# Attention exponentials in PSUM, an output stored channel-major, and k and v in one projection

## The chip, the cores and the metric

The kernel runs on one core of a Trainium2 chip. The metric is device time in microseconds (us) of one execution. Five engines take part. PE multiplies matrices, DVE (VectorE) and ACT (ScalarE) work elementwise, POOL (GpSimd) here only issues gathers, and SP here only issues plain DMAs. SBUF is the on-chip memory with 128 partitions; PSUM is the small memory that PE writes into, eight banks of 512 float32 columns per partition.

## The reference

Four residual layers over 8 images of 64 x 64 tokens with 256 channels; `_gn` is a group norm without parameters. All numbers are float32.

```python
x = x + L0(_gn(x))   # deformable convolution: depthwise conv, layernorm, gelu -> 72 points per token, each
                     # a bilinear gather of a 32-channel group, weighted by a softmax mask, then w_out
x = x + L1(_gn(x))   # nearest of 1024 codes, replaced by the code
x = x + L2(_gn(x)):  # linear attention, 8 heads of 32 channels
    q, k, v = split(x @ w_qkv);  q = softmax(q over the head's channels) * scale;  k = softmax(k over tokens)
    context = k^T v  (per head);  out = (q context) @ w_out
x = x + L3(_gn(x)):
    x0, x1, x2 = (xf @ w_i + b_i for i in 1..3)         # one number per token
    sm = softmax(x0[:, None] * x1[None, :], axis=0)     # 4096 x 4096 per image
    gate = sigmoid(x2 @ sm);  out = gate * xf
```

## The kernel before

An image is 32 tiles of 128 tokens, or 8 blocks of 512. Activations are kept channel-major: partition = channel, two halves `h` of 128 channels. All engines run written-out programs, and each engine takes its instructions strictly in order; semaphores tie the engines together.

The work on three images overlaps. While POOL gathers for image b (`pair`, L654: per tile 72 gathers of 128 rows each into one of two slots of `gath`), DVE sums the gathered rows of the tile before (`sum_a`, `sum_b`, `sum_c`: a product with weights held in the PSUM bank `psW`, L1450, and a reduction, L1457, both in two halves). Beside that runs the *post* work, layers 1 to 3 of image b-1, and the *front* work, the table, norm and points of image b+1. The schedule gives each tile of gathers a fixed piece of the post and front work. The post stages are: the codebook (`vq`, 8 tiles of gathers), the maximum of k (`kmax`, 4), the projections and the context (`qkv`, 8), the output of layer 2 (`out`, 2), the three numbers per token (`pre`, 2) and layer 3's attention (`att`, 8). In the `att` stage the front work is `ln_a` to `ln_e`: the depthwise convolution (L1325), a layernorm and the points. The first image has only front work beside its gathers, the seventh (counted from 0) no front work beside its own, and the post work of that last image runs alone when all gathers are done.

POOL may start on a slot when the sum of the tile that used it is done (`samp_ready`).

The places that the change touches:

- `att_a`, `att_b` (ACT from L778, DVE from L1250, PE from L1006, SP from L586). For each tile of 128 tokens (a *quarter* of a block) ACT writes exp(x0 x1 - bound) over 4096 tokens in four pieces of 1024 columns into two SBUF buffers `ex` in turn (L788), with the sum as a by-product. DVE multiplies each piece by x2 and sums it (L1255, `tensor_tensor_reduce`, the trace's CUSTOM_DVE_ANT_0). Then follow five small instructions on 128 x 1 or 128 x 2 numbers, with one exp on ACT (L797) between them, that give the gate. PE transposes the normed tile and the tile itself to token-major (L1012, L1013), ACT copies one of them (L795), DVE forms gate * normed + x (L1277), and SP stores 128 x 256 numbers (L589).
- `project` and `qkv_c` (PE from L945): k, v and q of a tile in three products of 256 columns each, plus a one-row product that subtracts k's maximum. The context of a tile is four products into `psM`, which DVE adds to `ctxa` in SBUF (L1202).
- `pre_a`, `pre_b`: x0 and x2 as rows spread over all partitions by weights spread beforehand (`w13`), x1 by eight products with one column each into `psM` (L1229 adds the bias).
- `post_start` and `post_end`: the codebook and `w_qkv` of the next post image are loaded when `big_free` says that the last one is done.

Of the kernel before, what the change touches and what calls it, by code (L numbers as in the profile page):

```python
# [109 lines left out]
def build(nc, t, out):  # L110
# [14 lines left out]
    with ctx:  # L125
# [18 lines left out]
        wx = sb("wx", [P, 2048])  # L144
        w_qkv = wx[:, 0:CH * 3 * C].rearrange("p (h n) -> p h n", h=CH)
        ex = wx[:, :].rearrange("p (s n) -> p s n", s=2)
# [4 lines left out]
        w13 = sb("w13", [P, 2, CH, P])  # L151
# [3 lines left out]
        kmrow = sb("kmrow", [1, C])  # L155
# [16 lines left out]
        wout = sb("wout", [P, QT, NW])  # L172
# [20 lines left out]
        ke, vv = R3[:, C:2 * C], R3[:, 2 * C:3 * C]  # L193
        qe, qn = R3[:, 3 * C:4 * C], R3[:, 4 * C:5 * C]
        xs, outt = R3[:, C:2 * C], R3[:, 2 * C:3 * C]
# [14 lines left out]
        dn, dn2 = sb("dn", [P, 2, 4]), sb("dn2", [P, 2])  # L210
        rec, feat, gex, gate = (sb(k, [P, 1]) for k in ("rec", "feat", "gex", "gate"))
        gate1 = sb("gate1", [P, 1])
# [4 lines left out]
        ctxa = sb("ctxa", [P, CH, P + 1])  # L217
        cm = gt
        M = sb("M", [P, CH, C])
        xmn = sb("xmn", [P, 2, CHUNKS])  # L220
# [14 lines left out]
        def scores_of(q):  # L235
# [14 lines left out]
                       "vq_diag": 2, "km_red": 1, "q_sub": 1, "q_acc": 1, "o_upd": 1, "l_red": 1, "a_ttr": 2,  # L250
                       "a_out": 1, "xp_rel": 2, "tab_free": 2, "x1_free": 1, "off_stored": 1, "out_free": 1},
# [273 lines left out]
        def _(sp):  # L525
# [60 lines left out]
            def att_b(pi, s, q, par, i):  # L586
                m = (pi * CHUNKS + s) * QT + q
                sp.wait_ge(S["a_out"], m + 2)
                sp.dma_start(out[at(pi, 1), at(s * CHUNK + q * P), :].rearrange("b p c -> p (b c)"), outt)\  # L589
                    .then_inc(S["outst"], 16)  # L590
                sp.wait_ge(S["outst"], (m + 1) * 16)
                sp.sem_inc(S["out_free"], 1)
# [92 lines left out]
        def _(act):  # L685
# [42 lines left out]
            def kmax_end(pi):  # L728
                act.wait_ge(S["km_row"], pi + 1)
                act.activation(kmrow[:, :], psM[0:1, 0:C], ACT.Copy, scale=-1.0).then_inc(S["km_rowc"], 1)  # L730
# [15 lines left out]
            def qkv_b(pi, s, q, par):  # L746
# [4 lines left out]
                act.activation(vv, psP[:, 1, C:2 * C], ACT.Copy).then_inc(S["q_ev"], 1)  # L751
# [322 lines left out]
        def _(dve):  # L1074
# [453 lines left out]
```

## Time and profile before

| what | value |
|---|---|
| three runs | 24697.54, 24709.57 and 24722.51 us, median 24709.57 us |
| the profiled execution | 24692.97 us, span 24691.2 us |
| POOL busy | 17720.2 us, 72% of the span |
| DVE, ACT busy | 13111.3 us (53%), 3646.0 us (15%) |
| PE, weight loads busy | 8243.8 us (33%), 5771.5 us (23%) |
| chain that ended last, by engine | POOL 71%, issue 24%, PE 2%, DVE 1%, ACT 1% |
| the table of slices, POOL | 4 in the first slice, 7 in the next 37, then 1 and 0 |

The chain is followed back from the last instruction. "Issue" is time in which an engine waited for nothing that the profile shows. In the views by stretch a busy time is followed by the number of instructions in brackets, and the clock is the share of 2.4 GHz that was granted to PE.

### The profile page before, as it was taken

What the parts mean: (1) busy time and instruction counts of PE and PEld (TensorE: products, weight loads), DVE (VectorE), ACT (ScalarE), POOL (GpSimd) and SP (SyncE); (2) the same over time, 40 slices, a digit from 0 to 9 for tenths busy, and PEclk for the clock granted to TensorE, in tenths of its full rate; (3) what the DMA queues carried; (4) which work ended last, traced back from release to release, by engine and by line L of the source; (5) the groups of instructions that cost most, each with busy time, mean ns of one, the idle gap of its engine ahead of it and who ended that gap; (6) DMA issues with size and microseconds to landing.
All of it is one profiled execution on the core that took longest, in us unless ns stands there. A gap on an engine that the chain in (4) does not pass through costs nothing.

```text
span 24691.2 us, 136554 instructions
## 1 busy us (share of the span) xinstructions
PE 8243.8 (33%) x30664; PEld 5771.5 (23%) x30664; DVE 13111.3 (53%) x14606; ACT 3646.0 (15%) x7029; POOL 17720.2 (72%) x18436
## 2 busy tenths in 40 slices
PE   2002132531424224341334414243243423333054
PEld 2001121321313122231223213132131312222043
DVE  5434554457534675347644486445753467533554
ACT  1000000113001220103101130011300022000214
POOL 4777777777777777777777777777777777777710
PEclk6555566665766556665666657666575656656586
DMA  2222222232222222232222322223222222222211
GB/s 83 66 73 80 65 79 79 81 94 79 76 80 87 85 81 78 79 94 75 82 80 78 95 74 82 78 81 93 79 76 81 90 83 76 72 63 80 68 40 38
DMA packets 1064967, 1912.49 MB, mean 77 GB/s; under 512 B 328689, under 2 KB 567537, under 8 KB 1064562
## 3 DMA queue, kind: packets, MB, share of 16 engines
q0 software_dynamic: 589824, 1209.14, 17.7%
q1 hardware_dynamic: 474738, 699.17, 8.5%
q14 instruction: 300, 2.46, 0.0%
q8 instruction: 105, 1.72, 0.0%
HBM read 1582.98 MB, written 324.01 MB: 77 GB/s over the span
## 4 chain that ended last, share of the span: by engine, by line
POOL 71%; issue 24%; PE 2%; DVE 1%; ACT 1%; DMA 0%; POOLq 0%; SPq 0%; ACTq 0%; DVEq 0%
POOL gath L654 71%; PE psP L868 1%; PE psF L868 1%; PE psM L868 0%; ACT wx L788 0%; DVE i L1135 0%; DVE big L1128 0%; DVE m L1132 0%; PE psO L868 0%; ACT R L697 0%; DVE wx L1255 0%; DVE samp L1457 0%; POOLq L651 0%; ACT R L750 0%; SPq L532 0%
## 5 line engine op out<-in xcount | busy, mean ns | idle before, releaser
L654 POOL DMA_INDIRECT gath<-table,win x18432 | 17720.0, 961 | 5836.0 <-issue 5836.0
L1450 DVE TENSOR_TENSOR gath<-gath,psW 128x4608 f32<-128x4608 f32 x512 | 2532.7, 4947 | 6651.7 <-DMA gath<-table,win 6651.7
L1457 DVE TENSOR_REDUCE samp<-gath 128x128 f32<-128x4608 f32 x512 | 4065.4, 7940 | 3.2
L856 ACT ACTIVATE sT<-psS 128x256 f32<-128x256 f32 x256 | 98.1, 383 | 10160.9 <-PE psS L1059 10160.9
L788 ACT ACTIVATE wx<-big,nb,x1c 128x1024 f32<-128x1024 f32 x1024 | 1259.8, 1232 | 2044.3 <-DVE dn L1255 2017.4
L1255 DVE CUSTOM_DVE_ANT_0 wx<-wx,big 128x1024 f32<-128x1024 f32 x1024 | 1244.8, 1224 | 431.1 <-ACT wx L788 382.4
L868 PE MATMUL psF<-w_in,stg 128*128 128x256 f32 x4352 | 1294.2, 466 | 270.1 <-ACT stg L820 246.6
L1059 PE MATMUL psS<-cst,samp 128*128 128x128 f32 x512 | 144.6, 376 | 3469.2 <-DVE samp L1457 3468.4
L868 PE MATMUL psP<-wx,R 128*128 128x256 f32 x3072 | 1192.5, 546 | 152.9 <-ACT R L697 139.2
L868 PE MATMUL psM<-big 128*128 128x128 f32 x8192 | 1137.5, 306 | 168.5 <-DVE big L1147 168.5
L868 PEld LDWEIGHTS psM<-big 128*128 128x128 f32 x8192 | 1112.6, 221 | 258.6 <-DVE big L1147 197.0
L868 PEld LDWEIGHTS psF<-w_in,stg 128*128 128x128 f32 x4352 | 1025.4, 240 | 530.2 <-issue 300.4
L1012 PE MATMUL psP<-cst,R 128*128 128x128 f32 x512 | 218.6, 428 | 2293.7 <-DVE R L1277 2249.8
L868 PE MATMUL psO<-R,cst 128*128 128x128 f32 x512 | 170.8, 428 | 2323.1 <-DVE R L1140 2323.1
L1059 PEld LDWEIGHTS psS<-cst,samp 128*128 128x128 f32 x512 | 63.8, 174 | 3569.4 <-issue 3065.1
L868 PEld LDWEIGHTS psP<-wx,R 128*128 128x128 f32 x3072 | 781.2, 272 | 430.6 <-ACT R L697 157.3
L1305 DVE SCALAR_TENSOR_TENSOR R<-bin_bc,cst,psF 128x256 f32<-128x256 f32 x952 | 410.4, 476 | 864.8 <-PE psF L868 864.8
L868 PE MATMUL psP<-R,wx 128*128 128x512 f32 x512 | 365.2, 879 | 1467.9 <-DVE km L1165 1173.3
L976 PE MATMUL psO<-cst,R 128*128 128x128 f32 x512 | 146.4, 381 | 1886.4 <-DVE R L1199 1886.4
L697 ACT ACTIVATE R<-xp,nrmP 128x128 f32<-128x128 f32 (+1 forms) x1408 | 734.5, 571 | 270.7 <-PE psF L868 193.1
L1325 DVE SCALAR_TENSOR_TENSOR R<-pad,dwk,R 128x512 f32<-128x512 f32 x1024 | 683.7, 744 | 0.0
L868 PEld LDWEIGHTS psO<-R,cst 128*128 128x128 f32 x512 | 106.3, 259 | 2415.4 <-DVE R L1140 2415.4
(177 smaller groups left out, 13314.2 us busy)
## 6 DMA issues: line engine op xcount, KB each, us to landing
gath<-table,win POOLq DMA_INDIRECT x18432
xp<-x SPq DMA_DIRECT2D x384, 512.0 KB, 4.1
table<-R SPq DMA_DIRECT2D x238, 512.0 KB
x<-xp SPq DMA_DIRECT2D x128, 512.0 KB, 2.9
R<-in_xT SPq DMA_DIRECT2D x112, 512.0 KB, 5.3
sampling<-wout SPq DMA_DIRECT2D x64, 720.0 KB, 3.6
win<-sampling SPq DMA_DIRECT2D x256, 180.0 KB, 2.4
xr<-in_xT SPq DMA_DIRECT2D x256, 128.0 KB
```

Of the source, the lines that this page charges most:

```text
L654: pool.indirect_dma_start(gath[:, slot, k, :], None, table[:, :], bass.IndirectOffsetOnAxis(ap=win[:, slot, k:k + 1].bitcast(U32), axis=0))\
L697: last = act.activation(dst(h), src(h), ACT.Identity, bias=nrm[kind][:, 9, h:h + 1], scale=nrm[kind][:, 8, h:h + 1])
L788: act.activation(ex[:, j % 2, :], x02[:, 0, j * 1024:(j + 1) * 1024], ACT.Exp, bias=nb[:, 2, at(s * QT + q, 1)], scale=x1c[:, at(s * QT + ...
L868: return pe.matmul(dst, lhsT, rhs, start=first, stop=last)
L976: ins = pe.transpose(psO[:, h * P:(h + 1) * P], qn[:, h * P:(h + 1) * P], ident)
L1012: pe.transpose(psP[:, 0, k], gt[:, h, :], ident)
L1059: ins = pe.transpose(psS[:, 0, h, :], samp[:, h * P:(h + 1) * P], ident)
L1255: dve.tensor_tensor_reduce(ex[:, j % 2, :], ex[:, j % 2, :], x02[:, 1, j * 1024:(j + 1) * 1024], 1.0, 0.0, ALU.mult, ALU.add, dn[:, 1, j:j ...
L1305: ins = dve.scalar_tensor_tensor((tabt0 if first else tabt)[:, slot, :, a, :], bin_bc[:, :].rearrange("p (g c) -> p g c", g=G), valid[:, a ...
L1325: dve.scalar_tensor_tensor(dst, src, dwk[:, h, k:k + 1], dst, ALU.mult, ALU.add)\
L1450: dve.tensor_tensor(quads, quads, wps[:, 4 * j * HK:4 * (j + 1) * HK].unsqueeze(2) .broadcast_to([P, HK * 4, GC]), ALU.mult).then_inc(S["c ...
L1457: return dve.tensor_reduce(samp[:, j * P:(j + 1) * P].rearrange("p (g c) -> p g c", g=G // 2), gath[:, slot, j * HK:(j + 1) * HK, :].rearr ...
```

## The change

- `att`: the two buffers of exponentials are now the two PSUM banks of `psP`, 512 columns each, so a quarter takes eight pieces where it took four. The product with x2 reads and writes PSUM. Gates are computed once per block of 512 tokens, on 128 x 4 numbers. The output stays channel-major: DVE puts the four gates on diagonals (`dg4`), PE spreads them over the partitions with one product of 512 columns into `psM`, DVE multiplies the normed block `gn` by it and adds the block `xp`. SP stores 512 KB per block straight from `xp`, and the host transposes the output. The eight transposes, the copies (L795) and the token-major buffers are gone. ACT norms a whole block at its first quarter, and waits there for the add of the block before.
- `qkv`: k and v come from one projection of 512 columns; the one-row product covers all 512. The context is summed in PSUM over the whole stage, between an opening and a closing product with zeros, with a column of ones beside v; `ctxa` and its addition are gone. `ctx_end` transposes the masked context through PE and ACT.
- `pre`: x1 comes like x0 and x2 as a spread row, into `psO`; DVE picks the diagonal out of it with one product and one reduction. `w13` is gone: the weights are read with a repeated column.
- `post_end` waits for the last product with x2 (`a_ttr`) where it waited for the last store; `wout` of the points lies in the memory of `w_qkv`.

```diff
-        ex = wx[:, :].rearrange("p (s n) -> p s n", s=2)
-        wout = sb("wout", [P, QT, NW])
+        wout = wx[:, 0:QT * NW].rearrange("p (q n) -> p q n", q=QT)
...
             def att_b(pi, s, q, par, i):
...
-                sp.wait_ge(S["a_out"], m + 2)
-                sp.dma_start(out[at(pi, 1), at(s * CHUNK + q * P), :].rearrange("b p c -> p (b c)"), outt)\
+                if q < QT - 1:
+                    return
+                c = pi * CHUNKS + s
+                sp.wait_ge(S["a_out"], c + 2)
+                hold(sp)
+                sp.dma_start(halves(out, pi, s * CHUNK, CHUNK), xp[:, par, :, :]).then_inc(S["outst"], 16)
+                sp.wait_ge(S["outst"], (c + 1) * 16)
+                sp.sem_inc(S["xp_rel"], 1)
...
                 if q == 0:
                     act.wait_ge(S[f"xp{par}"], (pi * 24 + 20 + i + 1) * 16)
-                affine(lambda h: gt[:, h, :], lambda h: xp[:, par, h, q * P:(q + 1) * P], "P")\
-                    .then_inc(S["a_gt"], 1)
+                    act.wait_ge(S["a_out"], pi * CHUNKS + s + 1)
+                    affine(lambda h: gn[:, h, :], lambda h: xp[:, par, h, :], "P").then_inc(S["a_gn"], 1)
...
-                for j in range(4):
-                    act.wait_ge(S["a_ttr"], m * 4 + j + 1)
+                for j in range(CHUNKS):
+                    act.wait_ge(S["a_ttr"], m * CHUNKS + j + 1)
                     hold(act)
-                    act.activation(ex[:, j % 2, :], x02[:, 0, j * 1024:(j + 1) * 1024], ACT.Exp,
+                    act.activation(psP[:, j % 2, :], x02[:, 0, j * CHUNK:(j + 1) * CHUNK], ACT.Exp,
...
-                over_h(psP[:, 1, 0:C], lambda h: gt[:, h, :], lambda h: w_qkv[:, h, C:2 * C], more=True)
-                mm(psP[:, 1, 0:C], ones_m[0:1, :], kmrow[0:1, :], False, True)
-                over_h(psP[:, 1, C:2 * C], lambda h: gt[:, h, :], lambda h: w_qkv[:, h, 2 * C:3 * C])
+                over_h(psP[:, 1, :], lambda h: gt[:, h, :], lambda h: w_qkv[:, h, C:3 * C], more=True)
+                mm(psP[:, 1, :], ones_m[0:1, :], kmrow[0:1, :], False, True)
...
-                    mm(psM[:, a:a + P], vv[:, k], ke[:, k])
-                    ins = mm(psM[:, a + P:a + P + 1], ke[:, k], ones_m[:, 0:1])
+                    ins = mm(psM[:, h * (P + 1):(h + 1) * (P + 1)], ke[:, h * P:(h + 1) * P], vv[:, h, :], False, False)
...
-                dve.tensor_scalar(x1c[:, at(c * QT, QT)], psM[:, 0:QT], b3[:, 1:2], None, ALU.add)\
-                    .then_inc(S["l_red"], 1)
+                dve.scalar_tensor_tensor(dg4, psO[:, :].rearrange("p (q n) -> p q n", q=QT), b3[:, 1:2],
+                                         ident.unsqueeze(1).broadcast_to([P, QT, P]), ALU.add, ALU.mult)\
+                    .then_inc(S["l_own"], 1)
...
+                dve.tensor_reduce(x1c[:, at(c * QT, QT)], dg4, AX.X, ALU.add).then_inc(S["l_red"], 1)
...
-                    dve.tensor_tensor_reduce(ex[:, j % 2, :], ex[:, j % 2, :], x02[:, 1, j * 1024:(j + 1) * 1024],
-                                             1.0, 0.0, ALU.mult, ALU.add, dn[:, 1, j:j + 1]).then_inc(S["a_ttr"], 1)
+                    dve.tensor_tensor_reduce(psP[:, j % 2, :], psP[:, j % 2, :], x02[:, 1, j * CHUNK:(j + 1) * CHUNK],
+                                             1.0, 0.0, ALU.mult, ALU.add, dn[:, q, 1, j:j + 1]).then_inc(S["a_ttr"], 1)
...
+                dve.tensor_tensor(dg4, ident.unsqueeze(1).broadcast_to([P, QT, P]),
+                                  gate[:, :].unsqueeze(2).broadcast_to([P, QT, P]), ALU.mult).then_inc(S["a_dg"], 1)
...
+                dve.tensor_tensor(gn, gn, psM[:, :].unsqueeze(1).broadcast_to([P, CH, CHUNK]), ALU.mult)\
+                    .then_inc(S["a_gg"], 1)
+                dve.wait_ge(S["a_gg"], c + 1)
+                dve.tensor_tensor(xp[:, par, :, :], gn, xp[:, par, :, :], ALU.add).then_inc(S["a_out"], 1)
...
-                dve.wait_ge(S["out_free"], (pi + 1) * TILES + 1)
+                dve.wait_ge(S["a_ttr"], (pi + 1) * (TILES * CHUNKS) + 2)
```

On DVE, at the end of the last `att` stage, the kernel before has this in every quarter; the four products with x2 (`wx` is the buffer of exponentials, `big` holds x2, `dn` the sums) stand as one, and the last row is the gated output:

```order
L1254 REGISTER_ALU
L1255 ISA wx,dn<-wx,big 128x1024
L1255 ISA dn 128x1
...
L1258 TENSOR_REDUCE dn<-dn 128x2
L1260 RECIPROCAL rec<-dn 128x1
L1262 TENSOR_TENSOR feat<-dn,rec 128x1
L1269 REGISTER_ALU
L1270 TENSOR_SCALAR gate<-gex 128x1
L1272 RECIPROCAL gate<-gate 128x1
L1277 SCALAR_TENSOR_TENSOR R<-psP,gate,R 128x256
```

At the same place the changed kernel has, after the last of the 32 products of a block (`M` holds the diagonals `dg4`, `R` the normed block `gn`):

```order
L1254 REGISTER_ALU
L1255 ISA psP,dn<-psP,big 128x512
L1255 ISA dn 128x1
...
L1262 TENSOR_REDUCE dn<-dn 128x8
L1264 RECIPROCAL rec<-dn 128x4
L1266 TENSOR_TENSOR feat<-dn,rec 128x4
L1268 TENSOR_SCALAR gate<-gex 128x4
L1270 RECIPROCAL gate<-gate 128x4
L1273 TENSOR_TENSOR M<-cst,gate 128x512
L1282 TENSOR_TENSOR R<-R,psM 128x1024
L1285 TENSOR_TENSOR xp<-R,xp 128x1024
```

The products are half as long and twice as many, the chain behind them stands once per block, and three longer instructions end it.

On PE, in the `qkv` stage of the last image, one tile is in the kernel before (`psM` takes the context, `psP` the projections):

```order
L868 MATMUL psM<-R 128x128
L868 MATMUL psM<-cst,R 128x1
...
L868 MATMUL psP<-wx,R 128x256 x2
L868 MATMUL psP<-kmrow,cst 128x256
L868 MATMUL psP<-wx,R 128x256 x4
L976 MATMUL psO<-cst,R 128x128 x2
```

and in the changed one:

```order
L870 MATMUL psM<-vv,R 128x129 x2
L870 MATMUL psP<-wx,R 128x512 x2
L870 MATMUL psP<-M,cst 128x512
L870 MATMUL psP<-wx,R 128x256 x2
L976 MATMUL psO<-cst,R 128x128 x2
```

Four context products became two, and seven projections of 256 columns became three of 512 and two of 256.

## Rows read from the trace of the kernel before

**Rows 1.** Groups of instructions, whole run: count | busy us, mean ns | idle before, releaser.

```profile
L654 POOL DMA_INDIRECT gath<-table,win x18432 | 17720.0, 961 | 5836.0 <-issue 5836.0
L1255 DVE CUSTOM_DVE_ANT_0 wx<-wx,big 128x1024 f32<-128x1024 f32 x1024 | 1244.8, 1224 | 431.1 <-ACT wx L788 382.4 <-issue 48.0
L788 ACT ACTIVATE wx<-big,nb,x1c 128x1024 f32<-128x1024 f32 x1024 | 1259.8, 1232 | 2044.3 <-DVE dn L1255 2017.4 <-DVE nb L1246 25.9 <-issue 1.0
L697 ACT ACTIVATE R<-xp,nrmP 128x512 f32<-128x512 f32 x384 | 289.8, 803 | 270.0 <-PE psF L868 193.1 <-PE psP L868 35.1 <-DMA xp<-x 24.9
```

**Rows 2.** Busy time per stretch: length, PE, PEld, DVE, ACT, POOL (count), clock, DMA, GB/s.

```profile
5400.00:6000.00 600.00, 108.88 (x378) 87.71 (x378) 480.96 (x703) 223.29 (x394) 461.94 (x454) 0.52 0.25 73
20000.00:20600.00 600.00, 96.07 (x362) 77.77 (x363) 482.38 (x710) 223.97 (x395) 462.08 (x453) 0.53 0.25 73
18000.00:18600.00 600.00, 252.97 (x1140) 175.29 (x1140) 340.94 (x285) 30.44 (x52) 453.61 (x481) 0.71 0.27 79
2400.00:3000.00 600.00, 87.46 (x311) 72.16 (x312) 354.90 (x392) 59.45 (x92) 457.38 (x469) 0.53 0.23 66
22900.00:23500.00 600.00, 44.70 (x164) 31.00 (x164) 337.98 (x416) 165.17 (x318) 458.30 (x466) 0.50 0.23 66
```

**Rows 3.** Timeline of POOL, first and last gather: start us, us, instruction, idle before.

```profile
219.70 1.30 POOL L654 DMA_INDIRECT gath<-table,win  x1 [219.24 <-issue]
...
23555.48 0.94 POOL L654 DMA_INDIRECT gath<-table,win  x1 [0.30 <-issue]
```

**Rows 4.** Timeline of POOL, then DVE, in the attention stage beside image 5.

```profile
17116.28 1.99 POOL L654 DMA_INDIRECT gath<-table,win  x1 [0.30 <-issue]
...
17116.22 1.23 DVE L1255 CUSTOM_DVE_ANT_0 wx<-wx,big 128x1024 f32<-128x1024 f32 x1 [1.12 <-ACT wx L788]
```

**Rows 5.** Timeline of POOL, then DVE, in the codebook stage beside image 6.

```profile
18049.61 0.94 POOL L654 DMA_INDIRECT gath<-table,win  x1 [0.30 <-issue]
...
18048.88 1.27 DVE L1128 SCALAR_TENSOR_TENSOR big<-psF,x2c,big 128x1024 f32<-128x1024 f32 x1
```

**Rows 6.** Busy time per stretch behind the last gather: qkv, qkv, pre, attention.

```profile
24176.00:24219.00 43.00, 36.09 (x96) 24.94 (x96) 9.30 (x24) 9.28 (x26) 0.00 (x0) 0.51 0.04 12
24261.00:24290.00 29.00, 22.98 (x96) 16.36 (x96) 8.88 (x24) 7.77 (x23) 0.00 (x0) 0.86 0.06 18
24343.00:24425.00 82.00, 58.16 (x192) 32.44 (x192) 11.41 (x26) 21.52 (x32) 0.00 (x0) 0.75 0.18 57
24425.00:24691.00 266.00, 34.88 (x128) 22.88 (x128) 199.39 (x454) 203.99 (x387) 0.00 (x0) 0.50 0.08 28
```

**Rows 7.** Timeline of ACT, then DVE, first quarter of the last attention stage.

```profile
24426.61 1.24 ACT L788 ACTIVATE wx<-big,nb,x1c 128x1024 f32<-128x1024 f32 x1 [1.04 <-DVE nb L1246]
...
24429.34 1.24 ACT L788 ACTIVATE wx<-big,nb,x1c 128x1024 f32<-128x1024 f32 x1 [0.18 <-DVE dn L1255]
...
24427.97 1.23 DVE L1255 CUSTOM_DVE_ANT_0 wx<-wx,big 128x1024 f32<-128x1024 f32 x1 [2.03 <-ACT wx L788]
...
24433.20 0.16 DVE L1258 TENSOR_REDUCE dn<-dn 128x2 f32<-128x8 f32 x1
...
24434.41 0.49 DVE L1277 SCALAR_TENSOR_TENSOR R<-psP,gate,R 128x256 f32<-128x256 f32 x1
```

**Rows 8.** Timeline of PE: pre stage, then context product, last image.

```profile
24414.94 5.37 PE L868 MATMUL psP<-R,w 128*128 128x512 f32 x8 [2.98 <-DVE x1c L1229]
...
24194.28 0.43 PE L868 MATMUL psM<-cst,R 128*128 128x1 f32 x2
```

**Rows 9.** Timeline of DVE: the sum of one tile, first and last step.

```profile
17161.81 4.95 DVE L1450 TENSOR_TENSOR gath<-gath,psW 128x4608 f32<-128x4608 f32 x1 [7.39 <-DMA gath<-table,win]
...
17198.99 7.97 DVE L1457 TENSOR_REDUCE samp<-gath 128x128 f32<-128x4608 f32 x1
```

**Rows 10.** Waits of DVE in 20000 to 20700 us: total, times, longest.

```profile
DVE gath L1450 <- DMA gath<-table,win: 45.0, 7, 7.6
```

**Rows 11.** Chain that ended last, whole run, where the last image's work starts.

```profile
23611.54 10.91 DMA wx<-in_w_qkv
```

More of the change, by code:

```diff
@@ L209, in build @@
         rden = sb("rden", [P, CH])
-        dn, dn2 = sb("dn", [P, 2, 4]), sb("dn2", [P, 2])
-        rec, feat, gex, gate = (sb(k, [P, 1]) for k in ("rec", "feat", "gex", "gate"))
-        gate1 = sb("gate1", [P, 1])
+        dn, dn2 = sb("dn", [P, QT, 2, CHUNKS]), sb("dn2", [P, QT, 2])
+        rec, feat, gex, gate, gate1 = (sb(k, [P, QT]) for k in ("rec", "feat", "gex", "gate", "gate1"))
         xmm = sb("xmm", [P, 2])
@@ L729, in kmax_end @@
                 act.wait_ge(S["km_row"], pi + 1)
-                act.activation(kmrow[:, :], psM[0:1, 0:C], ACT.Copy, scale=-1.0).then_inc(S["km_rowc"], 1)
+                act.activation(kmrow[:, 0:C], psM[0:1, 0:C], ACT.Copy, scale=-1.0).then_inc(S["km_rowc"], 1)
             def q_normed(pi, s, q, par):
@@ L979, in ctx_end @@
             def ctx_end(pi):
[L980 removed]
+                mm(psM[:, 0:CH * (P + 1)], kmrow[0:1, C:C + P], cst[0:1, 0:CH * (P + 1)], False, True)\
+                    .then_inc(S["m_ctx"], 1)
+                pe.wait_ge(S["m_own"], pi * 3 + 3)
+                pe.wait_ge(S["q_T"], (pi + 1) * TILES + 1)
                 for h in range(CH):
[L982 removed]
+                    ins = pe.transpose(psO[:, h * P:(h + 1) * P], cm[:, h, :], ident)
+                ins.then_inc(S["m_tr"], 1)
+                pe.wait_ge(S["m_ev"], pi + 1)
+                for h in range(CH):
+                    ins = mm(psM[:, h * C:(h + 1) * C], cmT[:, h, :], w_o2[:, h, :])
                 ins.then_inc(S["m_mm"], 1)
@@ L1183, in qkv_b @@
                 dve.wait_ge(S["q_mm"], m + 2)
+                dve.wait_ge(S["q_n"], m + 1)
+                hold(dve)
                 dve.tensor_reduce(qmx[:, :], heads(psP[:, 0, 0:C]), AX.X, ALU.max).then_inc(S["q_own"], 1)
@@ L1523 @@
         put(f"b{i}", inputs[f"L3_conv_b{i}"])
-    out = nc.dram_tensor("out", (B, N, C), F32, kind="ExternalOutput").ap()
+    out = nc.dram_tensor("out", (B, CH, P, N), F32, kind="ExternalOutput").ap()
     build(nc, t, out)
     r = run(nc, [arrays], core_ids=[0])
-    return r.results[0]["out"].reshape(B, H, W, C)
+    return r.results[0]["out"].reshape(B, C, N).transpose(0, 2, 1).reshape(B, H, W, C)
```

132 lines of the change are left out of this document (59 added, 73 removed).

## Prediction

> **What bounds the kernel now.** I read the groups of instructions first. POOL runs one kind of instruction, 18432 gathers, busy 961 ns each and idle some 0.3 us before each, and the 5836 us of idle time are put down to "issue", to no other engine [rows 1]. The timeline of POOL gives the frame: the first gather starts at 219.70 us and the last at 23555.48 us [rows 3]. So 23336 of 24691 us are one queue of gathers that waits for nobody, and behind them 1135 us follow in which the last image's post work runs alone. The change can reach the end in two ways: through the length of a gather, and through those 1135 us.
>
> The busy time per stretch shows that a gather's length depends on the stage beside it [rows 2]. In 600 us POOL issues 481 gathers beside the codebook stage (1.2474 us each), 469 beside the points alone (first image, 1.2793), 466 beside layer 3's attention alone (image 7, 1.2876), and 453 to 454 beside both (1.3230; six images show it, the first and the last of them stand in the rows). The timeline shows how: a gather takes 0.94 us, but 1.99 us where it falls on products with x2, L1255, which read two operands from SBUF [rows 4]. A DVE instruction of the same length whose first tensor lies in PSUM, L1128, leaves the gather beside it at 0.94 [rows 5]. So what lengthens gathers is the second SBUF operand, not that DVE is busy.
>
> **The gathers.** A post `att` stage lasts 8 tiles, 576 gathers. Beside both kinds of work it costs 576 x (1.3230 - 1.2474) = 43.6 us, beside the points alone 576 x 0.0319 = 18.4 us, beside attention alone 576 x 0.0402 = 23.1 us [rows 2]. The attention's share is therefore 43.6 - 18.4 = 25.2 us in six images and 23.1 us in the seventh: 174 us. The products that cause it, 7 x 128 of 1.224 us [rows 1], are 1097 us of DVE time, so 0.159 us of delay per us. In the changed kernel they read one operand from PSUM, like L1128. New instructions with two SBUF operands are, per block, the diagonals (512 columns) and the last add (1024). With 1.04 ns per column on DVE (4608 columns in 4.95 us [rows 9], 1024 in 1.224) they take 0.69 and 1.22 us, for 56 blocks 107 us, times 0.159 is 17 us. I take -157 us. Bounds: no relief at all, +17; relief without new delay, -174.
>
> **Does DVE keep up?** Its order is fixed, and behind each `att_a` stand the points, the sums and so POOL's slots. In 20000 to 20700 us it waited 45.0 us for gathers, 6.1 per tile of 95.3 us [rows 10], so its own stream is some 89 us long. The pieces lengthen it: two pieces now take 2.73 us from an exponential to the next in the same buffer (24426.61 to 24429.34 [rows 7]), of which 1.36 lie before the product starts and 1.37 behind. With 0.84 ns per column on ACT (1024 columns in 1.232 us, 512 in 0.803 [rows 1]) and 1.04 on DVE, half a piece is 0.43 and 0.53 us shorter: 0.93 + 0.84 = 1.77 us for two, 0.885 each, 7.1 us per quarter where it was 5.5. That is +1.6 us in each of four quarters. Three gate chains less save some 5 us per tile, the chain with diagonal, multiply and add costs some 3 more, and the wait of ACT for the block before some 2.5. I come to +6.5, 95.7 us per tile, against 89.8 + 2.3 + 0.3 = 92.4 of POOL. DVE then falls 3 us behind with each tile, 26 us in the stage. It has room: the sum of a tile ends 45 us after it starts (17161.81 to 17206.96 [rows 9]), and the next tile's gathers take 90. The cover is gone above 98 us per tile; then POOL waits.
>
> **The tail, stage by stage.**
> - Start. The codebook is loaded when the last image but one is done; the loads take 10.91 us, all of it on the chain [rows 11]. The store that SP waits for ahead of them now comes after diagonal, spread, multiply and add, and is four times as large: +7 (0 to +10).
> - `qkv`. Per tile four context products on PE become two: the two pairs of single-column ones, 0.43 us each [rows 8], go. The projections stream 2048 columns where they streamed 1792, in five products for seven, so they gain nothing for sure. I take -0.4 us per tile (0 to -0.8), -13 for 32.
> - Opening, closing and transposing the context: +3.
> - `pre`. A block takes 82 / 8 = 10.25 us, PE 7.27 of it [rows 6], of which eight instructions of 512 columns take 5.37 [rows 8]. Four more of these replace 1.9 us of single-column ones: -0.2 to +0.8. DVE gets a product and a reduction of 512 columns, 0.69 us each, for an instruction of 0.2, and PE waits for DVE there: +1.2. Together +13 for eight blocks (+8 to +16).
> - `att`. The stage takes 266 us [rows 6], 262 from the first exponential to the last output. New, per block: the norm of 512 columns twice (0.803 each, overlapped 1.5); 32 x 0.885 = 28.3; from there to the end of the last product 0.8; the gate chain 1.2 (24433.20 to 24434.41 [rows 7]); the diagonals 0.7; the spreading product 1.8 (two instructions of up to 0.9, above 0.67 [rows 8], at the clock of 0.50 [rows 6]); multiply and add 2.6. That is 36.9 us, 295 for eight, and some 5 of table loads, which the 262 hold too: 300, +38. Nothing hides this, since ACT waits at a block's first quarter for the add of the block before. Bounds: a PSUM operand makes DVE's piece at most 0.05 slower (1.27 in rows 5 against 1.23 in rows 4), and 0.10 off or on each piece gives +12 to +64.
> - Last store, four times as large: +2.
>
> The sum of the tail is 7 - 13 + 3 + 13 + 38 + 2 = +50.
>
> The Trainium skill speaks against the pieces in PSUM (VectorE: DVE Perf Modes, section "The TRN2 errata"): it lists 58 fixed cycles for a VectorE instruction from SBUF and 120 from PSUM, which at 0.96 GHz is 65 ns per product. The row of L1128 shows at most 50 ns. By the page's figures one loop of two pieces would be 1.83 us, the last stage some 8 us longer, and the time 24611 us, an estimate.
>
> **The sum.** -157 + 50 = -107 us. Against the profiled execution, 24692.97 us, that is 24586. The median of the three runs is 24709.57, 17 us above the profiled one, so I put the forecast at 24603 us, 0.43% below the median.
>
> **The rivals.**
> 1. *No relief.* The change doesn't do what it says: products with one operand and the result in PSUM hold POOL up as before. Then +17 + 50 = +67, 24777 us. For it: no row shows DVE writing PSUM. Against it: rows 5. 6%.
> 2. *DVE becomes the bound (the slower side).* From 98 us per tile POOL waits for `samp_ready`. If a piece costs 1.2 us where I count 0.885, the stream is 105.8 us, 7.8 too long, 62 us per image, 374 in six, and the last stage takes 81 more: 25058 us. For it: in rows 4 DVE already waits 1.12 us for ACT in one quarter. Against it: the durations scale by column in both engines' rows. 4%.
> 3. *The clock in the last qkv stage.* Its eight blocks take 29 us at a granted clock of 0.86 or 43 at 0.51 [rows 6], five near the one and three near the other, 282 in all. With less PE work per tile all might be fast, 8 x 29 = 232: 24553 us; or all slow, 344: 24665 us. 12% and 10%.
> 4. *Half the relief,* because single instructions delay a gather more per us than rows of them do: -79 + 50 = -29, 24681 us. 8%.
>
> **How the numbers follow.** My own case has 60%, with a range of its own from 24560 to 24650, from the bounds of the tail's terms. The range reaches from 24535, below the fast qkv stage, to 24710, above half the relief, and leaves out rivals 1 and 2 and the edges. About 0.2%, 49 us, is what a measurement can tell from no change. Below 24660: nearly all of my case, the fast stage, half of the slow one, 0.74. Between 24660 and 24759: the rest of these and rival 4, 0.16. Above: rivals 1 and 2, 0.10.
>
> **What would show it.** The count of gathers in 600 us beside attention should rise from 453 to some 468, and to 480 in image 7, while the one beside the codebook stays at 481. The last gather should start near 23399. Behind it some 1185 us should follow in place of 1135, with 300 in the attention stage, and POOL's idle before a gather should stay at 0.3. Wrong would be: gathers of 1.0 to 2.0 us beside L1255; gaps of POOL above 1 us in the `att` stages; a piece well above 0.9 us; a qkv stage far from 269.

## The result and the profile after

The changed kernel takes 24654.92 us (median of 19 runs, 24651.66 to 24692.96), the kernel before 24709.57 us (19 runs, 24686.94 to 24728.98). The ratio is 0.998, with a 95% interval of 0.9973 to 0.9987: some 0.2% faster. Forecast was 24603 us, 107 less than before; it measured 55 less. The direction was right; three terms of the sum were off. The time lies 5 us above the range that the prediction gave its own case (24560 to 24650), inside the whole range (24535 to 24710).

The profiled executions are 24691.2 and 24653.1 us long, 38.1 apart. (The profiled execution of before was 17 us below its median, that of the changed kernel at its own.) The groups of instructions, as in [rows 1]:

```profile
L654 POOL DMA_INDIRECT gath<-table,win x18432 | 17595.3, 955 | 5836.6 <-issue 5836.0 <-DVE samp L1464 0.6
L789 ACT ACTIVATE psP<-big,nb,x1c 128x512 f32<-128x512 f32 x2048 | 1583.4, 773 | 1315.9 <-DVE dn L1255 1198.2 <-DVE nb L1247 30.6
L1255 DVE CUSTOM_DVE_ANT_0 psP<-psP,big 128x512 f32<-128x512 f32 x2048 | 1427.5, 700 | 788.2 <-ACT psP L789 740.3 <-issue 9.8
```

POOL still waits for nobody: 0.6 us in all for `samp_ready`. A gather takes 955 ns where it took 961. Its first and last instruction in POOL's timeline, against 219.70 and 23555.48 in [rows 3]:

```profile
220.28 1.30 POOL L654 DMA_INDIRECT gath<-table,win  x1 [219.83 <-issue]
...
23431.43 0.94 POOL L654 DMA_INDIRECT gath<-table,win  x1 [0.30 <-issue]
```

So the queue of gathers is 23211.1 us long where it was 23335.8: **124.7 us less, 157 were forecast.** Busy time per stretch, to be held against [rows 2] (attention and points, codebook, points alone, attention alone; the number in brackets behind POOL's time counts gathers):

```profile
20000.00:20600.00 600.00, 84.72 (x272) 66.46 (x272) 500.93 (x810) 245.80 (x510) 458.35 (x465) 0.53 0.26 74
18000.00:18600.00 600.00, 228.93 (x972) 153.74 (x972) 317.43 (x251) 32.80 (x55) 453.40 (x482) 0.68 0.28 80
2400.00:3000.00 600.00, 86.23 (x310) 70.98 (x310) 356.85 (x393) 58.69 (x91) 456.83 (x470) 0.53 0.24 66
23100.00:23300.00 200.00, 9.57 (x26) 5.78 (x26) 123.75 (x181) 69.55 (x163) 151.55 (x160) 0.51 0.24 67
```

Attention alone is quiet now (160 in 200 us, as many as beside the codebook). Attention with points stands at 465, not at the 468 forecast and below the 470 of points alone. Something new beside attention still holds gathers.

Behind the last gather follow 1220.7 us where 1134.8 were: **86 more, 50 were forecast.** The stages codebook with its loads, qkv, pre and attention, in busy time per stretch:

```profile
23432.40:23889.60 457.20, 302.82 (x1556) 206.60 (x1556) 258.59 (x363) 55.06 (x97) 0.00 (x0) 0.91 0.11 38
23889.60:24189.70 300.10, 236.79 (x516) 107.48 (x516) 60.67 (x162) 71.39 (x196) 0.00 (x0) 0.68 0.05 14
24244.90:24343.90 99.00, 60.74 (x96) 24.48 (x96) 22.30 (x40) 24.46 (x36) 0.00 (x0) 0.78 0.16 48
24343.90:24649.50 305.60, 16.60 (x16) 4.01 (x16) 226.39 (x576) 233.50 (x537) 0.00 (x0) 0.50 0.07 22
```

The same boundaries (end of the last gather, the reduction of `kmx`, the last scaling of q, the root of the norm, the first exponential, the last output) give for both kernels:

| part | before | after | difference | forecast |
|---|---|---|---|---|
| gathers, first to last | 23335.8 | 23211.1 | -124.7 | -157 |
| start and codebook | 448.8 | 457.2 | +8.4 | +7 |
| qkv | 284.1 | 300.1 | +16.0 | -13 |
| context's end, output | 51.4 | 55.2 | +3.8 | +3 |
| pre | 86.0 | 99.0 | +13.0 | +13 |
| attention | 262.4 | 305.6 | +43.2 | +38 |
| last store | 2.1 | 3.6 | +1.5 | +2 |

### The profile page after: what moved, and what is told of

The parts are those of the page before. It is cut to its first block, busy times and chain, and to the rows that moved or that the text cites. A ratio compares the mean times of both kernels' runs of the same rounds, so it can differ in the third digit from the quotient of the medians.

```text
span 24653.1 us, 132076 instructions
## 1 busy us (share of the span) xinstructions
PE 8061.5 (33%) x27000; PEld 5098.2 (21%) x27000; DVE 13313.3 (54%) x15435; ACT 3899.6 (16%) x8253; POOL 17595.5 (71%) x18436
## 4 chain that ended last, share of the span: by engine, by line
POOL 66%; issue 25%; DVE 4%; PE 3%; ACT 2%; DMA 0%; POOLq 0%; DVEq 0%; SPq 0%; ACTq 0%
POOL gath L654 66%; PE psP L870 1%; ACT psP L789 1%; PE psF L870 1%; DVE gath L1457 1%; DVE samp L1464 0%; PE psM L870 0%; PE psO L870 0%; DVE dn L1255 0%; DVE psP L1255 0%; DVE R L1332 0%; DVE i L1131 0%; DVE big L1124 0%; DVE m L1128 0%; DMA wx<-in_w_qkv 0%
## 5 line engine op out<-in xcount | busy, mean ns | idle before, releaser
L1255 DVE CUSTOM_DVE_ANT_0 psP<-psP,big 128x512 f32<-128x512 f32 x2048 | 1427.5, 700 | 788.2 <-ACT psP L789 740.3
L789 ACT ACTIVATE psP<-big,nb,x1c 128x512 f32<-128x512 f32 x2048 | 1583.4, 773 | 1315.9 <-DVE dn L1255 1198.2
L870 PE MATMUL psP<-wx,R 128*128 128x512 f32 (+1 forms) x2048 | 1127.3, 688 | 172.9 <-ACT R L697 125.6
L697 ACT ACTIVATE R<-xp,nrmP 128x128 f32<-128x128 f32 (+1 forms) x1024 | 610.3, 645 | 923.6 <-DVE xp L1285 654.7
L1182 DVE TENSOR_REDUCE qmx<-psP 128x8 f32<-128x256 f32 x256 | 108.6, 424 | 1143.8 <-PE psP L870 1128.4
L1033 PE MATMUL psF<-cst,R 128*128 128x128 f32 x504 | 124.0, 427 | 1738.9 <-DVE R L1332 1738.9
L762 ACT ACTIVATE big<-psO 128x256 f32 x256 | 98.3, 384 | 3619.0 <-PE psO L976 3619.0
```

The costliest lines, as they stand in the source:

```text
L697: last = act.activation(dst(h), src(h), ACT.Identity, bias=nrm[kind][:, 9, h:h + 1], scale=nrm[kind][:, 8, h:h + 1])
L789: act.activation(psP[:, j % 2, :], x02[:, 0, j * CHUNK:(j + 1) * CHUNK], ACT.Exp, bias=nb[:, 2, at(s * QT + q, 1)], scale=x1c[:, at(s * QT ...
L870: return pe.matmul(dst, lhsT, rhs, start=first, stop=last)
L1033: ins = pe.transpose((psP4 if first else psF4)[:, q, h * P:(h + 1) * P], cv[:, h, q * P:(q + 1) * P], ident)
L1255: dve.tensor_tensor_reduce(psP[:, j % 2, :], psP[:, j % 2, :], x02[:, 1, j * CHUNK:(j + 1) * CHUNK], 1.0, 0.0, ALU.mult, ALU.add, dn[:, q, ...
```

## Experiments

All but the two controls at the end are edits of the changed kernel. The executions of one kernel lie up to 70 us apart, so what an edit is worth is read from its stage in the profile and not from the medians alone. The two questions are what still holds gathers, and why the tail is 36 us longer than worked out. In the trace of the changed kernel the timelines of POOL and DVE around one last add (L1285, two SBUF operands) show:

```profile
11257.73 1.71 DVE L1448 TENSOR_TENSOR wx<-R 128x576 f32<-128x576 f32 x2
...
11258.82 1.45 POOL L654 DMA_INDIRECT gath<-table,win  x1 [0.30 <-issue]
...
11260.52 1.20 DVE L1282 TENSOR_TENSOR R<-R,psM 128x1024 f32<-128x1024 f32 x1
11260.57 0.94 POOL L654 DMA_INDIRECT gath<-table,win  x1 [0.31 <-issue]
11261.76 1.22 DVE L1285 TENSOR_TENSOR xp<-R,xp 128x1024 f32<-128x1024 f32 x1
11261.82 1.98 POOL L654 DMA_INDIRECT gath<-table,win  x1 [0.30 <-issue]
```

The multiply with one operand in PSUM leaves its gather at 0.94; the add behind it makes one of 1.98. The gather begins 0.06 us behind the add and ends 2.04 behind it, so it ran its 0.94 from 1.10 on. That the two meet is no accident of this block. The last product of the points (L1448, two SBUF operands) holds the gather at 11258.82, which ends 1.45 later; the add starts 2.32 us behind the end of L1448 and so meets the second gather after it. It is so in all 48 blocks beside points: the end of L1448 lies 2.32 ahead of the add and the gather 0.06 behind its start in 36 of them, 2.20 and 0.18 in 12. Image 7 has the same add, in another phase:

```profile
22857.02 0.95 POOL L654 DMA_INDIRECT gath<-table,win  x1 [0.30 <-issue]
22857.35 1.22 DVE L1285 TENSOR_TENSOR xp<-R,xp 128x1024 f32<-128x1024 f32 x1
22858.27 1.12 POOL L654 DMA_INDIRECT gath<-table,win  x1 [0.30 <-issue]
```

A gather already under way when the add begins is not held; the next one, 0.92 behind, ends 2.04 behind it again. This is theory A: a gather that begins under such an instruction is held until about 0.12 us before that ends. Theory B is the one of the prediction: so much delay per us of DVE time. The first four runs take them apart.

**Shift the add by 0.2 us** (`m4_mult_split`). The multiply ahead of it in four pieces:

```diff
-dve.tensor_tensor(gn, gn, psM[:, :]... [P, CH, CHUNK], ALU.mult)
+for h in range(CH):
+    for k in (slice(0, C), slice(C, 2 * C)):
+        dve.tensor_tensor(gn[:, h, k], gn[:, h, k], psM[:, k], ALU.mult)
```

> The changed kernel with the multiply of the normalized input by the gates (one operand in PSUM) cut into four instructions of 256 columns; the last add stays as it is. In the trace of the changed kernel the gather beside the add begins 0.06 us (six blocks of an image) or 0.18 us (two blocks) behind the add's start and takes 1.98 or 1.86 us, in all six images with points; in image 7 it begins 0.91 behind and takes 1.12. Theory A (a gather that begins while a DVE instruction with two SBUF operands runs is held until about 0.12 us before that instruction's end, one that has already begun is not): the four pieces start the add some 0.2 us later, so the gather has begun and goes on at 0.94; the next one begins 1.1 behind and is hardly held. The 8 x 6 delays of 0.92 to 1.04 us vanish, the last gather starts 45 to 49 us earlier, at 23383 to 23387 where it was 23431.4, and the time is about 24608 us. Image 7 loses some 1 us. Theory B (the delay goes by DVE time with two SBUF operands, whatever the phase): nothing changes, last gather at 23431 +- 3.

Measured: 24649.35 us beside 24734.11 of before, ratio 0.9965 (0.9951 to 0.9979). The timelines at the same place:

```profile
11264.73 1.39 DVE L1284 TENSOR_TENSOR R<-R,psM 128x256 f32<-128x256 f32 x4
...
11266.04 0.94 POOL L654 DMA_INDIRECT gath<-table,win  x1 [0.31 <-issue]
11266.16 1.22 DVE L1287 TENSOR_TENSOR xp<-R,xp 128x1024 f32<-128x1024 f32 x1
11267.28 0.95 POOL L654 DMA_INDIRECT gath<-table,win  x1 [0.30 <-issue]
```

The gather is 0.12 us ahead of the add and runs on at 0.94; the next begins 1.12 behind and takes 0.95. The add itself is unchanged, so theory B falls. In absolute time the last gather moved less than expected (23420.66), for a reason outside the edit: in this profile a quiet gather takes 1.2507 us (360.2 us for 288) where it took 1.2483 (359.5 for 288) in the profiles above, 44 us over 18432 gathers. From here on gathers are given as excess: the 576 beside an image's attention stage, less twice the quiet time of 288 in the same execution, mean of images 1 to 6. It was 41.3 us before, 23.9 in the changed kernel, and is 14.5 here: 9.4 less per image, where A said 8.1.

**The add in two halves** (`a2_add_split`).

```diff
-dve.tensor_tensor(xp[:, par, :, :], gn, xp[:, par, :, :], ALU.add)
+for h in range(CH):
+    dve.tensor_tensor(xp[:, par, h, :], gn[:, h, :], xp[:, par, h, :], ALU.add)
```

> The changed kernel with only the last add cut into two instructions of 512 columns. Theory A (a gather that begins under a DVE instruction with two SBUF operands is held until about 0.12 us before that instruction's end): the gather that begins 0.06 us behind the first half is let in at its end, held some 0.43 us where it was 1.04; 0.6 us less for each of 48 adds, last gather near 23402 where it was 23431.4, time near 24626. Theory B (the delay goes by DVE time with two SBUF operands): nothing changes, 23431 +- 3.

Measured: 24711.93 us, ratio 0.9991 (0.9981 to 1.0); excess 24.3 per image, no gain. In the timelines of DVE and POOL:

```profile
11280.23 1.29 DVE L1286 TENSOR_TENSOR xp<-R,xp 128x512 f32<-128x512 f32 x2
11280.30 1.44 POOL L654 DMA_INDIRECT gath<-table,win  x1 [0.30 <-issue]
```

At the place itself A is right: the gather is let in between the halves, 1.44 for 1.98. But the total did not move, so A's forecast of 0.6 us less per add missed. Put down to the DVE instruction whose end they wait for, the long gathers of image 4 show where it went: the add fell from 8.1 to 3.8 us, while an instruction of the points (a step of the hat function, L1431 in this run) rose from 3.0 to 5.8, a subtraction there from 0.8 to 2.2 and the diagonals from 0 to 1.2. A delay taken away shifts the phase of all gathers that follow, and other instructions with two SBUF operands catch them.

**The add with one operand from PSUM** (`p_add_psum`).

```diff
-dve.tensor_tensor(gn, gn, psM...);  dve.tensor_tensor(xp[:, par, :, :], gn, xp[:, par, :, :], ALU.add)
+dve.tensor_tensor(psO[:, :], gn[:, 0, :], psM[:, :], ALU.mult)
+dve.tensor_tensor(psM[:, :], gn[:, 1, :], psM[:, :], ALU.mult)
+dve.tensor_tensor(xp[:, par, 0, :], psO[:, :], xp[:, par, 0, :], ALU.add)
+dve.tensor_tensor(xp[:, par, 1, :], psM[:, :], xp[:, par, 1, :], ALU.add)
```

> The changed kernel with the product of input and gates written to PSUM (two free banks), so that the last add reads one operand from PSUM and one from SBUF; four DVE instructions of 512 columns for two of 1024. If the last add is what was left of the delays (theories A and B alike), the gathers beside the products and the add take 0.94, the phase of gathers is 48 to 51 us shorter, last gather at 23380 to 23384, and the time is about 24607 us. Rival: the rest of the delay belongs to the points, which lie denser beside the shorter attention; then the last gather stays at 23431 +- 5.

Measured: 24664.9 us, ratio 0.997 (0.9959 to 0.9982). The excess is 14.6 per image, 9.3 less, and the stretch holds as many gathers as points alone:

```profile
20000.00:20600.00 600.00, 82.55 (x273) 64.48 (x274) 501.55 (x813) 247.69 (x512) 457.01 (x470) 0.53 0.25 74
```

So in these six images the add was all that the attention still cost beside the points. Against the kernel before, the excess fell by 26.7 per image (41.3 to 14.6).

**The exponentials back in SBUF, still 512 wide** (`x_ex_sbuf`): `ex = sb("ex", [P, 2, CHUNK])` in place of `psP` in L789 and L1255.

> The changed kernel with the exponentials in SBUF again, in two buffers of 512 columns, so that the products with x2 read two SBUF operands; the size of a piece stays at 512. Rival 1 (shorter pieces, not PSUM, gave the relief): the gathers stay as in the changed kernel, last gather at 23431 +- 10. Theory A (a gather that begins under such a product is held until shortly before its end): products half as long hold half as long but are twice as many; each holds by 0.58 x 0.58 / 2 / 1.25 = 0.135 us on average against 0.49 for 1224 ns, so about 55% of the delay of before, some 14 us per image: last gather near 23530. Theory B (by DVE time): 179 us of such products per image by 0.159 is 28 us, last gather near 23625, later than before the change. In the last attention stage, which nothing disturbs, the loop of two pieces shows what a PSUM operand costs DVE: 1.83 us as in the changed kernel if nothing, 1.77 if 0.03 per piece; that is 0 to 8 us of the stage.

Measured: 24944.73 us, ratio 1.0081 (1.0064 to 1.0098): slower than both kernels. The groups and a stretch beside attention and points:

```profile
L790 ACT ACTIVATE ex<-big,nb,x1c 128x512 f32<-128x512 f32 x2048 | 1651.4, 807 | 1418.6 <-DVE dn L1256 1336.3 <-DVE nb L1248 30.3 <-issue 1.3
L1256 DVE CUSTOM_DVE_ANT_0 ex<-ex,big 128x512 f32<-128x512 f32 x2048 | 1424.8, 699 | 842.4 <-ACT ex L790 751.6 <-issue 9.8
```

```profile
20000.00:20600.00 600.00, 110.35 (x335) 77.18 (x333) 447.78 (x717) 220.18 (x450) 464.05 (x447) 0.56 0.25 75
```

The product takes the same 0.70 us in both places, but the excess rises from 23.9 to 57.6 per image, and in image 7 from 4.4 to 31.0. The relief is PSUM's and not the piece's. How much shorter pieces in SBUF cost, both theories had too low: 96 gathers of image 4 wait for a product, 32 us in all, where 67 waited 27 us for the longer ones of before. What PSUM costs DVE is read in the last attention stage, from a product to the next one in the same buffer, first in SBUF, then in the changed kernel:

```profile
24906.13 0.69 DVE L1256 CUSTOM_DVE_ANT_0 ex<-ex,big 128x512 f32<-128x512 f32 x1 [0.38 <-ACT ex L790]
24906.97 0.81 ACT L790 ACTIVATE ex<-big,nb,x1c 128x512 f32<-128x512 f32 x1
...
24907.90 0.69 DVE L1256 CUSTOM_DVE_ANT_0 ex<-ex,big 128x512 f32<-128x512 f32 x1 [0.28 <-ACT ex L790]
```

```profile
24599.22 0.70 DVE L1255 CUSTOM_DVE_ANT_0 psP<-psP,big 128x512 f32<-128x512 f32 x1 [0.28 <-ACT psP L789]
24600.11 0.78 ACT L789 ACTIVATE psP<-big,nb,x1c 128x512 f32<-128x512 f32 x1
...
24601.05 0.70 DVE L1255 CUSTOM_DVE_ANT_0 psP<-psP,big 128x512 f32<-128x512 f32 x1 [0.28 <-ACT psP L789]
```

1.77 against 1.83 us for two pieces: the exponential that waits for the product starts 0.84 behind its start, or 0.89. The stage takes 298.2 us, 7.4 less. The Trainium skill (VectorE: DVE Perf Modes, section "The TRN2 errata") lists 62 cycles more for a VectorE instruction that reads PSUM and writes SBUF than for one that stays in SBUF; at its 0.96 GHz that is 65 ns, an estimate. The measured 0.06 per loop agrees with it, though the products here write PSUM too.

**The row of maxima over k alone** (`k_row256`), in `project`:

```diff
-mm(psP[:, 1, :], ones_m[0:1, :], kmrow[0:1, :], False, True)
+mm(psP[:, 1, 0:C], ones_m[0:1, :], kmrow[0:1, 0:C], False, True)
```

> The changed kernel; in the projection of k and v the product that subtracts the row of maxima streams 256 columns (k alone) where it streamed 512 (k, and zeros for v). In the last qkv stage of the changed kernel a tile takes 6.58 us at the full clock and 10.48 at the half one; before the change 6.16 and 10.25. Theory C (the 256 more columns of this product lie on the chain of a tile, and that is why the stage grew): a tile takes 6.15 to 6.2 at the full clock and 9.6 to 9.8 at the half one (0.85 us of columns less there), and the stage of 32 tiles is 14 us shorter at the full clock, up to 27 at the half one, 270 to 283 us where it was 296.9. Rival (the joint projection itself, or the clock, made the stage longer): 6.58 and 10.48 stay. The phase of gathers stays.

Measured: 24610.08 us (24603.28 to 24640.76), ratio 0.9963 (0.9947 to 0.9978). PE's timeline, the projection and the row product of the changed kernel, then of this one, and this one's qkv stage:

```profile
23908.51 1.96 PE L870 MATMUL psP<-wx,R 128*128 128x512 f32 x4 [0.40 <-issue]
23910.39 1.12 PE L870 MATMUL psP<-M,cst 1*128 1x512 f32 x2
```

```profile
24013.46 1.96 PE L870 MATMUL psP<-wx,R 128*128 128x512 f32 x4 [0.39 <-issue]
24015.34 0.69 PE L870 MATMUL psP<-M,cst 1*128 1x256 f32 x2
```

```profile
23922.90:24174.00 251.10, 184.90 (x516) 92.41 (x516) 60.77 (x162) 71.40 (x196) 0.00 (x0) 0.82 0.05 17
```

The row product is 0.43 us shorter and a tile takes 6.15 us at the full clock, as theory C says. The stage gains 49 us, not 14 to 27, since the granted clock rose too: 0.82 where it was 0.68. The profiled execution (24640.76 us) shows little of this in its time, because the stage ahead, which the edit does not touch, was long in it:

```profile
23431.10:23922.90 491.80, 339.39 (x1556) 232.89 (x1556) 258.64 (x362) 55.08 (x97) 0.01 (x1) 0.83 0.10 35
```

The codebook took 491.8 us at a clock of 0.83, where the changed kernel took 457.2 at 0.91. Three of the five executions lie near 24606 us, 35 lower, as this difference would have it; no profile shows that it is the cause.

**Single columns in pre** (`k_pre_cols`): eight products `mm(psO[:, q:q + 1], gn[...], w3[:, 1, h:h + 1])` per block and one small add, as in the kernel before.

> The changed kernel; in the pre stage the middle projection goes back to eight single-column matmuls per block and one small add on DVE, in place of two matmuls of 512 columns, a product with the diagonal and a reduction. If my working of this term is right, the stage takes 85 to 86 us where it took 98.4 (13.0 less), the rest of the time behind the last gather stays. Rival: PE alone sets the stage, then it stays within 3 us of 98.4.

Measured: 24649.18 us, ratio 0.9975 (0.9964 to 0.9987). Pre took 84.4 us, 14.6 less where 13.0 were expected. The qkv stage, which this edit does not touch, took 310.1 at 0.65: of nine profiles with 2048 projection columns per tile it is one of two that did; the others lie between 299.8 and 300.2.

**A second buffer for the normalized input** (`k_gn2`). In the changed kernel nothing covers the end of a block in the last stage (timelines of DVE, PE and ACT):

```profile
24603.68 0.70 DVE L1255 CUSTOM_DVE_ANT_0 psP<-psP,big 128x512 f32<-128x512 f32 x1
...
24605.79 0.69 DVE L1273 TENSOR_TENSOR M<-cst,gate 128x512 f32<-128x512 f32 x1
...
24606.53 2.08 PE L870 MATMUL psM<-M,cst 128*128 128x512 f32 x2 [36.30 <-DVE M L1273]
...
24609.90 1.22 DVE L1285 TENSOR_TENSOR xp<-R,xp 128x1024 f32<-128x1024 f32 x1
24611.16 1.52 ACT L697 ACTIVATE R<-xp,nrmP 128x512 f32<-128x512 f32 x2 [5.82 <-DVE xp L1285]
...
24613.51 0.70 DVE L1255 CUSTOM_DVE_ANT_0 psP<-psP,big 128x512 f32<-128x512 f32 x1 [2.38 <-ACT psP L789]
```

```diff
-act.wait_ge(S["a_out"], <the block before is done>);  affine(gn ...)
+act.wait_ge(S["a_out"], <the block before last is done>);  affine((gn, gn1)[par] ...)
```

> The changed kernel with a second buffer for the normalized input of the attention stage, so that ScalarE normalizes the next block and starts its exponentials without waiting for the add of the block before. In the last attention stage a block takes 38.38 us, and from the start of its last product to the first product of the next block 9.83. Theory D (this chain, which nothing covers, is a part of the +43 us): the normalization and the first two exponentials fall beside the gate chain, the 9.83 us become 7.4 to 7.6, and the stage of 305.6 us takes 287 to 290. Rival (DVE alone sets the block): less than 3 us. Beside the gathers DVE has slack, so their phase stays but for phases of single delays (+-15 us).

Measured: 24651.69 us, ratio 0.9977 (0.9966 to 0.9989). The stage took 288.9 us, 16.7 less:

```profile
24592.76 1.50 ACT L698 ACTIVATE gn<-xp,nrmP 128x512 f32<-128x512 f32 x2
...
24594.17 0.76 ACT L790 ACTIVATE psP<-big,nb,x1c 128x512 f32<-128x512 f32 x1
...
24597.49 1.22 DVE L1287 TENSOR_TENSOR xp<-R,xp 128x1024 f32<-128x1024 f32 x1
24598.64 0.69 DVE L1256 CUSTOM_DVE_ANT_0 psP<-psP,big 128x512 f32<-128x512 f32 x1
```

The exponentials are ready before the add ends, and the next product follows it at once. The profiled execution (24640.38 us) is 15 us shorter than that of the changed kernel; the median is only 3 shorter, as half of the executions lie between 24660 and 24674.

**Gates spread with the gate as weights** (`k_gate_pe`): `mm(psM[:, j * P:(j + 1) * P], gate[:, j:j + 1].broadcast_to([P, P]), ident)` four times, no diagonals.

> The changed kernel; the gates are spread over the partitions by four matmuls of 128 columns with a gate column as the weights and the unit matrix as the data, so that the diagonals (a DVE product of 512 columns with two SBUF operands) go. Expected: 0.7 us less per block at the end of the kernel, 5 to 6 us of the last attention stage (305.6). Beside the gathers the diagonals of image 7 held a gather by 0.5 us in each block (3.5 us in all) and in the other images none; but the add then starts 0.7 us earlier against the gathers, so theory A (held from the start of a gather to the end of the DVE instruction) lets the delay of the add change between 0 and 1.04 us per block, -48 to +2 us in all, while theory B gives -4.

Measured: 24668.78 us, ratio 0.9986 (0.9975 to 0.9997). The last stage took 299.8 us, 5.8 less, as expected (5 to 6); the excess of gathers fell to 21.9 per image, by phase, and to 3.5 in image 7.

**All together, with both controls** (`b_all_four`, `c_after`, `c_before`): the edits of `p_add_psum`, `k_row256`, `k_pre_cols`, `k_gn2` and `k_gate_pe` in one kernel.

> The changed kernel with four edits together: product of input and gates in PSUM (the last add reads one SBUF operand), the row of maxima over 256 columns, the middle projection of pre in single columns, the normalized input in two buffers, and the gates spread by matmuls with the gate as weights. By the single runs: gathers 9.4 us less per image in six images and some 1.5 in the seventh, -58 us; qkv 251 where it was 300, -49; pre -14.6; attention stage behind the gathers -16.7 and -5.8. Sum -144, median 24511 us against 24655 of the changed kernel, 24500 to 24530. If the clock of the qkv stage falls again as in the changed kernel (only the columns are saved, 14 to 27 us), 24533 to 24546. If the parts get into each other's way (DVE falls behind in the block end, gathers fall into new phases), above 24560.

> The changed kernel itself once more, beside the run above. If the stages read from its first profile are no accident of one run: qkv 300 +- 2 us at a mean clock of 0.69, 1221 +- 8 us behind the last gather, gathers beside attention and points 23.9 us per image over quiet ones, median 24655 on a chip whose quiet gathers take what they took there, some 37 us more on the other chip.

> The kernel before once more. Its times lie 42 us apart, those of the changed kernel mostly within 10. If this spread is the clock of the last qkv stage (284 us at 0.686 in the first profile), the stage takes another time here, between 255 and 330 us, and the span follows it; if the stage takes 284 +- 3 again, the spread is elsewhere.

Measured on one chip: this kernel 24563.73 us (24508.52 to 24565.98, ratio to before 0.993, 0.9916 to 0.9943), the changed kernel 24701.23 (24673.43 to 24725.77, ratio 0.9988, 0.9979 to 0.9997), before 24735.76. It beats both. Its median lies above both ranges that were expected (24500 to 24530, or 24533 to 24546 at a lower clock), at the mark set for parts that hinder each other; but held against the control of the changed kernel on the same chip it is 137.5 us less, where the single edits add up to 144. In its profile qkv and the last attention stage are:

```profile
23831.40:24080.30 248.90, 182.09 (x516) 91.60 (x516) 60.70 (x161) 71.31 (x196) 0.00 (x0) 0.83 0.05 17
...
24218.80:24503.00 284.20, 16.57 (x64) 14.25 (x64) 220.56 (x584) 233.04 (x537) 0.00 (x0) 0.50 0.07 24
```

The excess is 15.2 per image and 0.1 in image 7, pre 84.4. The profiled execution (24508.52) is where the sum of the single edits puts it (24511); four others are 50 to 57 us longer, and what they spend it on no profile shows. Two things differ between profiles of the same code and would be large enough: the quiet gather (44 us over a run) and the codebook stage (456 to 492 us). The attention stage gained 21.4, about what its two edits gave singly (22.5). The changed kernel's control repeats the stages that matter (attention 305.6, excess 23.9), but not qkv (310.6 at a clock of 0.65) nor the codebook (469.3), so 1242 us follow its last gather, not the expected 1213 to 1229.

The control of before took 24765.26 us, and my guess on its spread falls: qkv took 284.5 us at 0.69, as in the first profile. Between these two executions the difference lies in the quiet gather (1.2507 us here) and in the codebook stage:

```profile
23596.40:24076.80 480.40, 338.38 (x1566) 234.26 (x1566) 255.95 (x352) 51.62 (x82) 0.00 (x0) 0.84 0.11 36
```

It took 448.8 us at a clock of 0.91 in the first profile, and 480.4 here at 0.84.

## Why the prediction was right in sign and wrong in size

- **What bounds the kernel, and how a gather is held: right.** POOL's queue sets the frame, an operand in PSUM frees the gathers beside it (`x_ex_sbuf` takes this back), and the products' own 174 us went: with the add in PSUM too (`p_add_psum`) the excess is 178 us below that of before, 160 in six images and 18 in image 7.
- **The 17 us for new instructions with two SBUF operands: the step that failed.** I took the mean delay per us of many products (0.159) for single instructions. The last add costs 1.04 us in six and 0.92 in two blocks of each image with points, 8 per image, 48 in six; with image 7, where seven diagonals cost 0.5 each and the adds up to 0.19, it is some 53 us. -174 + 53 = -121, measured are -124.7. The points' last product (L1448) lets a held gather go 2.43 us ahead of the add; with 0.94 for this one, 0.30 to the next and 1.25 for that, the second one begins 0.06 behind the add's start, block after block. `m4_mult_split` and `p_add_psum` show that the add is what costs; that L1448 sets the phase is read from the trace, and no run moved L1448 alone. Rival 4 named this mechanism, at half the relief; it took some 30% of the 174 us.
- **qkv -13: wrong in sign.** I counted the 256 columns more as no loss because five products replaced seven. A tile takes 6.58 us at the full clock and 10.48 at the half one, where it took 6.16 and 10.25: the one-row product over zeros lies on the chain of the tile, and the single-column products that went did not (without them, but with 1792 columns as before, a tile of `k_row256` takes 6.15 at the full clock). `k_row256` gives back that and the clock. With it the fast stage of rival 3 (232 us) nearly came, 251; without it the rival's slow side (344) came only in part, 300.
- **Attention +38, measured +43.2.** A block took 38.38 us, not 36.9. Two pieces cost 1.83 us, not 1.77, which makes 32 x 0.03 = 1.0 of the 1.5; my own scaling held in SBUF, and the 1.83 by the Trainium skill (VectorE: DVE Perf Modes, section "The TRN2 errata"), which stood beside my sum, is what was measured. The block end took 9.1 us for 8.6. Eight blocks would so have been 12 us over the sum, and the stage is only 5.6 over its 300: the 5 us counted for table loads did not come (all blocks follow each other in 38.38 us, those with a table load too), and the norm of the first block lies ahead of the stage. That +38 came so near is in part luck.
- **DVE's stream: right.** The adds follow each other in 95.7 us on average, 95.2 to 96.4 (95.7 forecast), DVE no longer waits for gathers in 20000 to 20700 us, where it waited 45.0 [rows 10], and POOL waits 0.6 us in all. Rival 2 did not come.
- **Start, context, pre, last store: right,** each within 1.4 us. The load of `w_qkv` lands 74.9 us behind the last gather, where it landed 66.0 behind, and the codebook behind it takes as long as before (some 382 us in both profiles); in others it took up to 417, so that the sum of the start holds for two executions at the same clock (0.91).

With 53 for 17, +16 for -13 and +43 for +38 the sum would have been -37 by the profiled executions, which differ by 38.

## What to carry to other kernels

Price an instruction that can hold another engine's queue by where it begins in that queue's rhythm, not by a mean per us: one add with two SBUF operands behind a multiply of just one gather's length lost 1 us each time, and a fifth of a microsecond of shift freed it. Look for the instruction that sets the rhythm, the last one ahead that held the queue. When products are joined to save instructions, count the columns left on the chain of a tile, those that multiply zeros above all. A chain at the end of a block that hides beside gathers stands bare in the last image, and there a second buffer was worth 17 us.

## What the runs showed of the hardware

- A gather that begins under the add (1.22 us, two SBUF operands) ends 2.04 us behind the add's start, whether it began 0.06, 0.18, 0.92 or 1.04 us behind it; one that began 0.04 us ahead of it is free (0.94), and DVE is not held by a gather that came first (the add at 22857.35 takes its 1.22). The Trainium skill (SBUF — State Buffer, section "Who interferes with whom") says that of VectorE and GpSimd, where they share a port, the order of issue decides who blocks. The trace agrees where the gather comes second; where DVE comes second it shows no wait.
- With 256 columns fewer in one product of a tile the granted clock of the whole qkv stage was 0.82 and 0.83 (`k_row256`, `b_all_four`); in the nine profiles without this edit it was 0.65 to 0.69, and before the change, with as many columns in more products, 0.70 and 0.69. Why it rises is not shown.
- A quiet gather takes 1.2483 us in some executions and 1.2507 in others, 44 us over a run; nothing in the profiles says why.
